# State space stage over groups of four tiles with split products and paired decays; expert blocks from two halves in turn

## The chip, the core and the metric

The kernel runs on one core of a Trainium2 chip. TensorE does the matrix products, VectorE and GpSimd elementwise work, ScalarE activations, SyncE and other queues issue DMAs; each follows its own list of instructions and waits on semaphores. The metric is the device time of one execution in microseconds, lower is better.

## What is computed

A small vision model in float32: 64 images of 37 tokens (one class token and 36 patches), 256 features. After the patch embedding come an attention layer, a layer of 8 experts in which each token goes to one, a Mamba2 (state space) layer, and a layer of 8 experts in which each token goes to two. Of the state space layer the part that the change touches is this:

```python
zxbcdt = x @ W_in                       # z: 512, xBC: 768, dt: 8
dt = softplus(dt + dt_bias)
xBC = silu(conv(xBC, 4 taps along the tokens) + conv_b)
xs, Bm, Cm = xBC[:512], xBC[512:640], xBC[640:]
h = h * exp(dt * A) + dt * x * B;  y = h @ C     # 8 heads, a scan over 37 tokens
y = (y + D_skip * xh) * silu(z)
y = y * rsqrt(mean(y * y) + EPS) * rms_w @ W_out
y = y + x;  g = y @ glu_w + glu_b;  y = y + a * sigmoid(gate)
y = layernorm(y) * ln_w + ln_b
# experts, W1[e]: 256 x 1024, W2[e]: 1024 x 256
out = silu(xn @ W1[e] + b1[e]) @ W2[e] + b2[e]
```

## The kernel before

**Tiles and steps.** The 2368 tokens lie in 22 tiles (`NT`) of 111 tokens, three images each. The state space stage is `mamba`. Each engine has a list of pairs (lag, function) and `run` goes through steps t = 0, 1, ...: in step t each function of the list, in its order, works on tile t - lag. The first steps are written out, and a loop over four steps at a time does the rest. Semaphores join the engines, so the lists set the order on each engine.

**What a tile does.** GpSimd copies the tile's transposed tokens to `m_xs`. TensorE's `project` makes the six chunks of 128 channels (12 products of 128x128 by 111 columns in full float32, each in several passes, L1227) into the two banks of `psC`, two chunks in a bank. ScalarE's `keep_raw` copies them to `m_raw`, `first_tap` makes the first convolution tap (L1326), VectorE's `convolve` adds three taps over six chunks (18 instructions, L1397), and `activate` applies silu (L1340). `gates` makes z (L1243), `turn_x` turns the convolved x and makes B by C (L1251, L1254). The decays: GpSimd's `spread` multiplies the step sizes into two parts of `m_R` (L1165, 111x888 each), TensorE's `sums(0)` and `sums(1)` (L1279) add them up for four heads at a time into the one bank `psSeg`, ScalarE's `decay` takes exp into `m_W` (L1358), and VectorE's `decayed` multiplies by G (L1417). TensorE's `heads` (L1211) multiplies `m_W` with the inputs into `psY` behind the `skip_term` (L1260). After it come gating, `turn_y` (L1268), `output` (L1295), `residual` (y1, L1424), `turn_y1` (L1235), `linear_unit` (L1288) and normalisation; GpSimd does the roots and the affine part (L1189 to L1196). The two sums of a tile lie well apart in TensorE's list.

**Ahead of it** `step_sizes` normalises the tokens, makes the step sizes and ends in a chain of short instructions on VectorE with three exp and logarithm calls of ScalarE in it (L1062 to L1066).

**The experts.** `Sparse.place` counts how many tokens each expert has and gives each expert whole blocks of 128 tokens, in the order of the experts: 26 blocks in the first expert layer and 44 in the second, the last of which may be empty. `Sparse.experts` goes through the blocks. Block b uses slot b mod 2 of the buffers of weights. SyncE's queue loads the first weights (1 MB, L1740), the second weights (1 MB, L1748) and the biases (L1741, L1755) of a block's expert; a load of weights is skipped where the slot holds that expert already (`cond=lacking`: the expert of b against that of b - 2). The first weights of block b can only be loaded once the hidden values of block b - 2 are kept. TensorE turns the block's tokens (L1788), makes the hidden values (`up`, 32 records at L1801) and the output (`down`, 24 products at L1814).

```python
return e, None if isinstance(b, int) and b < 2 else e != load(b - 2)
...
pe.wait_ge(w1_in[s], since(b, k, 32))
```

## Time and profile before

| What | Value |
|---|---|
| Median of 3 runs | 1666.54 us |
| Lowest and highest of them | 1662.55 and 1676.63 us |
| Profiled execution | 1663.82 us, span 1662.0 us |
| TensorE busy | 1362.2 us (82%) |
| VectorE busy | 1009.8 us (61%) |
| ScalarE busy | 850.1 us (51%) |
| GpSimd busy | 437.2 us (26%) |
| Granted TensorE clock, mean | 0.894 |
| DMA | 125.24 MB, mean 75 GB/s |

The span goes from the first to the last instruction. Busy times are of one profiled execution. The first expert stage lies from about 560 to 790 us, the step sizes end at 847, the state space stage lies from 847 to about 1213, and the second expert stage from 1290 to 1630. A granted clock of 1.00 is 2.4 GHz, one of 0.50 is 1.2 GHz.

### The profile page before, as it was taken

The page shows a single profiled execution, that of the slowest core. Times are in us where ns is not written, and L with a number is a line of the kernel's source. Part 1 is how long each engine was busy: PE and PEld are TensorE (multiplying, and loading weights), DVE is VectorE, ACT ScalarE, POOL GpSimd, SP SyncE. Part 2 cuts the span into 40 slices and gives each one's busy share as a digit, 9 for nine tenths or more (in the row PEclk, how much of TensorE's full clock was granted, in tenths as well). Part 3 has the DMA queues.
Part 4 walks back from the last instruction along what each step waited for, and adds up shares of the span by engine and source line. Part 5 has one row for each costly group of instructions (what it writes and reads, how often), then busy time and mean ns, then how long its engine had stood idle before and what let it go on. Part 6 is the DMA issues. An engine that isn't in the chain of part 4 may idle for free. (4 is left out here: it accounts for less than half of the span.)

```text
span 1662.0 us, 32615 instructions
## 1 busy us (share of the span) xinstructions
PE 1362.2 (82%) x10510; PEld 1219.4 (73%) x10510; DVE 1009.8 (61%) x1804; ACT 850.1 (51%) x1776; POOL 437.2 (26%) x516
## 2 busy tenths in 40 slices
PE   7789999999985298899367998988772699999991
PEld 5578888888864298898356776766562599999991
DVE  3535666655676444545656889989657355555555
ACT  0234444444431075676356766666341477777770
POOL 1310000000005122221323566656420122222224
PEclk9899999999995598999568989998986799999995
DMA  7300000000003276671200000000010544534416
GB/s 234 99 1 2 2 1 2 1 0 0 0 1 116 85 241 213 231 258 43 63 0 1 1 1 1 0 0 0 1 46 16 184 159 158 172 138 156 158 48 182
DMA packets 63058, 125.24 MB, mean 75 GB/s; under 512 B 19196, under 2 KB 46105, under 8 KB 55048
## 3 DMA queue, kind: packets, MB, share of 16 engines
q1 hardware_dynamic: 51376, 100.76, 18.6%
q0 software_dynamic: 6720, 18.36, 3.5%
q10 hardware_dynamic: 4888, 5.20, 0.9%
q8 instruction: 39, 0.64, 0.2%
q14 instruction: 35, 0.29, 0.1%
HBM read 189.47 MB, written 16.60 MB: 124 GB/s over the span
## 5 line engine op out<-in xcount | busy, mean ns | idle before, releaser
L1801 PE MATMUL ffn_ps<-ffn_xbT,ffn_w 128*128 128x128 f32 x2240 | 272.5, 282 | 23.9 <-DMA ffn_bias<-in_b 23.8
L1801 PEld LDWEIGHTS ffn_ps<-ffn_xbT,ffn_w 128*128 128x128 f32 x2240 | 265.4, 198 | 27.0 <-issue 26.9
L1867 DVE TENSOR_TENSOR ffn_hid_low<-ffn_hid,ffn_hid_high 128x1024 fp32r<-128x1024 f32 x70 | 85.8, 1225 | 233.1 <-ACT ffn_hid_high L1843 233.1
L1837 ACT ACTIVATE ffn_hid<-ffn_ps,ffn_bias 128x128 f32<-128x128 f32 x560 | 159.7, 369 | 120.9 <-PE ffn_ps L1801 120.8
L1872 DVE TENSOR_TENSOR ffn_w_low<-ffn_w,ffn_w_high 128x2048 fp32r<-128x2048 f32 x70 | 160.5, 2292 | 39.1 <-ACT ffn_w_high L1849 39.1
L1814 PE MATMUL ffn_ps<-ffn_w_high,ffn_hid_high 128*128 128x256 f32 x560 | 167.1, 298 | 12.6 <-issue 6.7
L1710 POOL DMA_INDIRECT ffn_y_rows<-ffn_yb,ffn_target x70 | 69.2, 989 | 373.4 <-DVE ffn_yb L1861 373.4
L1814 PE MATMUL ffn_ps<-ffn_w_low,ffn_hid_high 128*128 128x256 f32 x560 | 161.0, 288 | 0.0
L1814 PE MATMUL ffn_ps<-ffn_w_high,ffn_hid_low 128*128 128x256 f32 x560 | 161.0, 288 | 0.0
L1397 DVE SCALAR_TENSOR_TENSOR m_acc<-m_raw,conv_w,m_acc 128x111 f32<-128x111 f32 x396 | 151.1, 450 | 12.5 <-ACT m_acc L1326 11.0
L1849 ACT ACTIVATE ffn_w_high<-ffn_w 128x2048 fp32r<-128x2048 f32 x70 | 133.0, 1900 | 1.1 <-DMA ffn_w<-in_W 1.1
L1814 PEld LDWEIGHTS ffn_ps<-ffn_w_high,ffn_hid_high 128*128 128x128 f32 x560 | 109.9, 196 | 17.1 <-issue 16.6
L1814 PEld LDWEIGHTS ffn_ps<-ffn_w_high,ffn_hid_low 128*128 128x128 f32 x560 | 110.0, 196 | 0.0
L1814 PEld LDWEIGHTS ffn_ps<-ffn_w_low,ffn_hid_high 128*128 128x128 f32 x560 | 109.9, 196 | 0.0
L1701 POOL DMA_INDIRECT ffn_xb<-ffn_x_rows,ffn_source x70 | 68.3, 976 | 142.2 <-POOLq L96 103.4
L1227 PE MATMUL psC<-m_xs,wx 128*128 128x111 f32 x528 | 85.4, 329 | 18.6 <-DVE after_r L1379 12.5
L1227 PEld LDWEIGHTS psC<-m_xs,wx 128*128 128x128 f32 x528 | 81.1, 242 | 21.9 <-issue 14.3
L685 DVE TENSOR_REDUCE top<-psS 111x8 f32<-111x888 f32 x44 | 47.6, 1082 | 74.9 <-PE psS L578 74.9
L649 ACT ACTIVATE pT<-psT 111x444 f32<-111x444 f32 x88 | 47.5, 540 | 84.6 <-PE psT L589 84.3
L513 POOL CAST xh<-xT 128x444 fp32r (+1 forms) x11 | 6.1, 554 | 305.2 <-PE psP L536 303.1
L638 ACT ACTIVATE qk<-psP 128x444 f32<-128x444 f32 x88 | 47.7, 542 | 60.9 <-PE psP L536 59.6
L400 PE MATMUL psE<-tok_wT,patches 128*111 128x256 f32 x264 | 65.2, 402 | 13.1 <-DMA patches<-in_patchesT 11.8
(253 smaller groups left out, 3365.6 us busy)
## 6 DMA issues: line engine op xcount, KB each, us to landing
ffn_w<-in_W SPq DMA_DIRECT2D x140, 1024.0 KB
ffn_bias<-in_b SPq DMA_DIRECT2D x70, 128.0 KB
patches<-in_patchesT SPq DMA_DIRECT2D x22, 333.0 KB
ffn_yg<-ffn_y_rows SPq DMA_DIRECT2D x21, 288.0 KB, 5.1
ffn_x_rows<-xr SPq DMA_DIRECT2D x22, 111.0 KB
ffn_x_rows<-ln_xn SPq DMA_DIRECT2D x22, 111.0 KB
out<-h SPq DMA_DIRECT2D x7, 288.0 KB
ffn_xb<-ffn_x_rows,ffn_source POOLq DMA_INDIRECT x70, 3.7
```

What stands on the lines that cost most here:

```text
L400: mm = nc.tensor.matmul(psE[0:TT, k % 2, 0:D], patches[:, k, kc, :], wT[:, kc, :], start=kc == 0, stop=kc == KP - 1)
L638: nc.scalar.activation(qk[:, (k // 2) % 2, 2 * n:2 * n + 2, :], psP[:, n % 2, 0:4 * TT].rearrange("p (c t) -> p c t", c=2), ACT.Copy).then ...
L1227: mm = nc.tensor.matmul(psC[:, u % 2, half * TT:(half + 1) * TT], wx[:, kc, ch * 128:(ch + 1) * 128], xs[:, k, kc, :], start=kc == 0, stop ...
L1397: ins = nc.vector.scalar_tensor_tensor(out=dst, in0=src, scalar=conv_w[:, ch, tap:tap + 1], in1=dst, op0=ALU.mult, op1=ALU.add)
L1701: pool.indirect_dma_start(xb[:, b % 2, j, :], None, self.x_rows, bass.IndirectOffsetOnAxis(ap=self.source[:, at:at + 1], axis=0))\
L1710: pool.indirect_dma_start(self.y_rows, bass.IndirectOffsetOnAxis(ap=self.target[:, at:at + 1], axis=0), yb[:, d % 2, j, :], None).then_inc ...
L1801: mm = nc.tensor.matmul(ps1[:, (s * NU + u) % 4, q * BLOCK:(q + 1) * BLOCK], w1[:, s, kc, f * 128:(f + 1) * 128], xbT[:, s, kc, :], start= ...
L1814: mm = nc.tensor.matmul(ps2[:, (s * SUB + j) % 2, 0:D], x[:, s, f, j * 128:(j + 1) * 128], w[:, s, f, :], start=f + m == 0, stop=f == KF - ...
L1837: ins = nc.scalar.activation(hid[:, f, :], ps1[:, (s * NU + u) % 4, q * BLOCK:(q + 1) * BLOCK], ACT.Silu, bias=bias1[:, s, f:f + 1])
L1849: nc.scalar.activation(w2h[:, s, :, :], w2[:, s, :, :], ACT.Copy).then_inc(w2_high, 1)
L1867: nc.vector.tensor_tensor(hidl[:, k % 2, :, :], hid[:, :, :], hidh[:, k % 2, :, :].bitcast(F32), ALU.subtract).then_inc(hid_low, 1)
L1872: nc.vector.tensor_tensor(w2l[:, k % 2, :, :], w2[:, k % 2, :, :], w2h[:, k % 2, :, :].bitcast(F32), ALU.subtract).then_inc(w2_low, 1)
```

## The change

**Projection and convolution over groups.** The tiles form groups of four (`GT`, the last has two). The tokens and the weights of `project` are split into a high part of reduced precision and the rest (`m_x_high`, `m_x_low`, `wx_high`, `wx_low`), and a chunk of a group is made by three products for each half of the features, over 444 columns, in one bank of `psC`. In steps 0, 1 and 2 of a group two chunks are made, none in step 3. A unit is one filling of a `psC` bank by such a chunk or by the z of a tile, and the units go through the two banks in turn. `keep_x` copies a chunk to `m_raw` and makes the last tap in the same go from `psC` into `m_xbc`; VectorE adds the other three taps in place over 444 elements, and silu is applied in place over two chunks. The weights wx are loaded and split in `step_sizes`. GpSimd splits the tokens of a group one group ahead.

**Decays in pairs.** The four sums of two tiles stand in every second step of TensorE's list, and `decay` takes the four exps in one stretch. `m_W` has three slots instead of two. All that follows the convolution has one lag more. `run` gets `NT` as its fifth argument, so that all steps are written out.

**The experts.** `lanes` gives block b the place b/2 (b even) or half + (b - 1)/2 (b odd) in the list of places in the order of the experts, half being 13 and 22: slot 0 goes through the first half and slot 1 through the second. The loads of the biases are skipped like those of the weights.

The core of the diff:

```diff
+            pool.wait_ge(wx_high_done, 1)
+            nc.gpsimd.tensor_tensor(wx_low[:, :, :], wx[:, :, :], wx_high[:, :, :].bitcast(F32), ALU.subtract)\
+                .then_inc(wx_low_done, 1)
...
+            act.wait_ge(wx_in, 16)
+            nc.scalar.activation(wx_high[:, :, :], wx[:, :, :], ACT.Copy).then_inc(wx_high_done, 1)
             nc.scalar.activation(A_exp[0:TT], A_log[0:TT], ACT.Exp)
...
+    GT = 4
+    GROUPS = [(lo, min(GT, NT - lo)) for lo in range(0, NT, GT)]
+    NW = 3
...
+        def projected(t):
+            if t >= NT or t % GT > 2:
+                return []
+            last = min(2, GROUPS[t // GT][1] - 1)
+            return list(range(2 * (t % GT), KC if t % GT == last else 2 * (t % GT) + 2))
+        units = []
+        for t in range(NT + 4):
+            units += [("x", t // GT, ch) for ch in projected(t)]
+            if t >= 4:
+                units.append(("z", t - 4))
+        unit = {u: n for n, u in enumerate(units)}
...
-            def stationary(i, k):
-                reused(pool, z_filled, i, U)
-                through(pool, i, passed)
-                nc.gpsimd.tensor_copy(xs[:, k, :, :], xT[:, :, cols(i)]).then_inc(xs_done, 1)
+            def split(gi):
+                lo, n = GROUPS[gi]
+                if gi:
+                    pool.wait_ge(unit_filled, unit["x", gi - 1, KC - 1] + 1)
+                nc.gpsimd.tensor_copy(xh[:, :, 0:n * TT], xT[:, :, cols(lo, n)]).then_inc(xh_done, 1)
+                pool.wait_ge(xh_done, gi + 1)
+                nc.gpsimd.tensor_tensor(xl[:, :, 0:n * TT], xT[:, :, cols(lo, n)],
+                                        xh[:, :, 0:n * TT].bitcast(F32), ALU.subtract).then_inc(xs_done, 1)
+            def split_ahead(i, k):
+                if i % GT == GT - 1 and i // GT + 1 < len(GROUPS):
+                    split(i // GT + 1)
...
+            def free_unit(u):
+                if u >= 2:
+                    pe.wait_ge(unit_freed, u - 1)
             def project(i, k):
-                pe.wait_ge(xs_done, i + 1)
-                for u in range(NU):
-                    if u == 0:
-                        reused(pe, raw_kept, i, 1, NU, 0)
-                    elif u == 1:
-                        reused(pe, zs_done, i, 2)
-                    else:
-                        pe.wait_ge(raw_kept, i * NU + 1)
-                    for half in range(2):
-                        ch = 2 * u + half
-                        for kc in range(KD):
-                            mm = nc.tensor.matmul(psC[:, u % 2, half * TT:(half + 1) * TT],
-                                                  wx[:, kc, ch * 128:(ch + 1) * 128], xs[:, k, kc, :],
-                                                  start=kc == 0, stop=kc == KD - 1)
-                    mm.then_inc(xbc_filled, 1)
+                gi = i // GT
+                n = GROUPS[gi][1] * TT
+                for ch in projected(i):
+                    u = unit["x", gi, ch]
+                    pe.wait_ge(xs_done, gi + 1)
+                    free_unit(u)
+                    at = slice(ch * 128, (ch + 1) * 128)
+                    for kc in range(KD):
+                        for q, (w, x) in enumerate(((wx_high, xh), (wx_high, xl), (wx_low, xh))):
+                            mm = nc.tensor.matmul(psC[:, u % 2, 0:n], w[:, kc, at], x[:, kc, 0:n],
+                                                  start=kc + q == 0, stop=kc == KD - 1 and q == 2)
+                    mm.then_inc(unit_filled, 1)
...
-            def sums(hf):
-                def fn(i, k):
+            def sums(of, hf):
+                def fn(first, k):
+                    if first % 2:
+                        return
+                    i = first + of
                     if hf == 0:
                         pe.wait_ge(R_done, i * 2 + 2)
-                    if not (isinstance(i, int) and i * 2 + hf < 1):
+                    if i * 2 + hf:
                         pe.wait_ge(seg_exp, i * 2 + hf)
                     for n, r in enumerate(R):
                         mm = nc.tensor.matmul(psS[0:TT, 0:HH * TT], after_r[0:TT, :],
-                                              r[0:TT, k % 2, hf * HH:(hf + 1) * HH, :], start=n == 0, stop=n == 1)
+                                              r[0:TT, i % 2, hf * HH:(hf + 1) * HH, :], start=n == 0, stop=n == 1)
                     mm.then_inc(seg_filled, 1)
...
-            run(pe, NT, U, [(4, heads), (0, project), (6, turn_y1), (3, sums(0)), (1, gates), (3, turn_x),
-                            (5, turn_y), (3, sums(1)), (3, skip_term), (6, linear_unit), (5, output)])
+            run(pe, NT, U, [(5, heads), (0, project), (7, turn_y1), (4, gates), (4, sums(0, 0)), (4, turn_x),
+                            (4, sums(0, 1)), (6, turn_y), (4, sums(1, 0)), (4, skip_term), (4, sums(1, 1)),
+                            (7, linear_unit), (6, output)], NT)
...
-            def keep_raw(i, k):
-                reused(act, conv_tap, i, 2, 3, 0)
-                for u in range(NU):
-                    act.wait_ge(xbc_filled, i * NU + u + 1)
-                    for half in range(2):
-                        ins = nc.scalar.activation(
-                            raw[:, k % 2, 2 * u + half, :, PAD:],
-                            psC[:, u % 2, half * TT:(half + 1) * TT].rearrange("p (b t) -> p b t", b=PER), ACT.Copy)
-                    ins.then_inc(raw_kept, 1)
+            def keep_x(i, k):
+                gi = i // GT
+                images = GROUPS[gi][1] * PER
+                for ch in projected(i):
+                    u = unit["x", gi, ch]
+                    act.wait_ge(unit_filled, u + 1)
+                    if gi:
+                        act.wait_ge(conv_tap, taps_upto[gi - 1, ch])
+                    if gi > 1:
+                        act.wait_ge(skipped, (gi - 1) * GT)
+                    src = psC[:, u % 2, 0:images * TOK].rearrange("p (b t) -> p b t", b=images)
+                    nc.scalar.activation(raw[:, ch, 0:images, PAD:], src, ACT.Copy)
+                    nc.scalar.activation(xbc[:, gi % 2, ch, 0:images * TOK].rearrange("p (b t) -> p b t", b=images),
+                                         src, ACT.Identity, scale=conv_w[:, ch, 3:4], bias=conv_b[:, ch:ch + 1])\
+                        .then_inc(unit_freed, 1)
...
+                chunks = projected(i)
+                if chunks:
+                    gi = i // GT
+                    act.wait_ge(conv_tap, taps_upto[gi, chunks[0]])
+                    own = xbc[:, gi % 2, chunks[0]:chunks[-1] + 1, 0:GROUPS[gi][1] * TT]
+                    nc.scalar.activation(own, own, ACT.Silu).then_inc(xbc_done, 1)
...
-            def decay(hf):
-                def fn(i, k):
-                    if hf == 0:
-                        reused(act, y_filled, i, 2)
-                    act.wait_ge(seg_filled, i * 2 + hf + 1)
-                    nc.scalar.activation(W[0:TT, k % 2, hf * HH:(hf + 1) * HH, :],
-                                         psS[0:TT, 0:HH * TT].rearrange("p (j t) -> p j t", j=HH), ACT.Exp)\
-                        .then_inc(seg_exp, 1)
-                return fn
+            def decay(first, k):
+                if first % 2:
+                    return
+                for i in (first, first + 1):
+                    reused(act, y_filled, i, NW)
+                    for hf in range(2):
+                        act.wait_ge(seg_filled, i * 2 + hf + 1)
+                        nc.scalar.activation(W[0:TT, i % NW, hf * HH:(hf + 1) * HH, :],
+                                             psS[0:TT, 0:HH * TT].rearrange("p (j t) -> p j t", j=HH), ACT.Exp)\
+                            .then_inc(seg_exp, 1)
...
-            run(act, NT, U, [(0, keep_raw), (6, keep_y1T), (3, decay(0)), (2, activate), (1, gate), (5, keep_yT),
-                             (3, decay(1)), (4, square), (6, half_gate), (0, first_tap)])
+            run(act, NT, U, [(0, keep_x), (2, activate), (7, keep_y1T), (4, gate), (4, decay), (6, keep_yT),
+                             (5, square), (7, half_gate)], NT)
...
             def convolve(i, k):
-                dve.wait_ge(tap0_done, i + 1)
-                for tap in range(1, 4):
-                    if tap > 1:
-                        dve.wait_ge(conv_tap, i * 3 + tap - 1)
-                    for ch in range(KC):
-                        src = raw[:, k % 2, ch, :, tap:tap + TOK]
-                        dst = acc[:, k % 2, ch, :].rearrange("p (b t) -> p b t", b=PER)
-                        ins = nc.vector.scalar_tensor_tensor(out=dst, in0=src, scalar=conv_w[:, ch, tap:tap + 1],
-                                                             in1=dst, op0=ALU.mult, op1=ALU.add)
-                    ins.then_inc(conv_tap, 1)
+                chunks = projected(i)
+                if not chunks:
+                    return
+                gi = i // GT
+                images = GROUPS[gi][1] * PER
+                dve.wait_ge(unit_freed, unit["x", gi, chunks[-1]] + 1)
+                done = taps_upto[gi, chunks[0]] - 3 * len(chunks)
+                for tap in range(3):
+                    for n, ch in enumerate(chunks):
+                        if tap:
+                            dve.wait_ge(conv_tap, done + (tap - 1) * len(chunks) + n + 1)
+                        dst = xbc[:, gi % 2, ch, 0:images * TOK].rearrange("p (b t) -> p b t", b=images)
+                        nc.vector.scalar_tensor_tensor(out=dst, in0=raw[:, ch, 0:images, tap:tap + TOK],
+                                                       scalar=conv_w[:, ch, tap:tap + 1], in1=dst,
+                                                       op0=ALU.mult, op1=ALU.add).then_inc(conv_tap, 1)
...
-            run(dve, NT, U, [(4, heads), (1, convolve), (3, inputs), (3, decayed), (7, normalise), (6, linear_unit),
-                             (5, residual), (9, lambda i, k: moments.of(dve, i, k, h_done))])
+            run(dve, NT, U, [(5, heads), (1, convolve), (4, inputs), (4, decayed), (8, normalise), (7, linear_unit),
+                             (6, residual), (10, lambda i, k: moments.of(dve, i, k, h_done))], NT)
...
-                                             numbers[0:TT, 0:NB].unsqueeze(2).broadcast_to([TT, NB, E]), ALU.is_le))
+                                             lanes[0:TT, :].unsqueeze(2).broadcast_to([TT, NB, E]), ALU.is_le))
...
-                    sp.dma_start(bias1[:, s, :], b1[e]).then_inc(w1_in[s], 16)
+                    sp.dma_start(bias1[:, s, :], b1[e], cond=lacking).then_inc(w1_in[s], 16)
...
+    def lanes(choices):
+        blocks = (choices * IMAGES * TOK - E) // BLOCK + E
+        half = -(-blocks // 2)
+        order = [n // 2 + (n % 2) * half for n in range(blocks)]
+        return np.tile(np.array(order, np.float32), (128, 1))
```

Two places show how instructions move. TensorE in a steady step of the state space stage, from behind the projection on: before, the two sums stand one ahead of the gates and one behind turn_y (L1235 is turn_y1, L1279 the sums, L1243 the gates, L1251 and L1254 turn_x, L1268 turn_y, L1260 the skip term, L1288 the linear unit, L1295 the output).

```order
L1279 MATMUL psSeg<-m_R_high,after_r 111x444
L1279 MATMUL psSeg<-m_R_low,after_r 111x444
L1243 MATMUL psC<-wz,m_xs 111x512 x2
L1251 MATMUL psX<-ident,m_xbc 111x128 x4
L1254 MATMUL psCB<-m_xbc 111x111
L1268 MATMUL psR<-ident,m_y 128x111 x4
L1279 MATMUL psSeg<-m_R_high,after_r 111x444
L1279 MATMUL psSeg<-m_R_low,after_r 111x444
L1260 MATMUL psY<-m_skips,m_xbc 111x128 x4
L1288 MATMUL psU<-wglu,m_y1T 111x512 x2
L1295 MATMUL psR<-wout,m_yT 111x256 x4
```

After, the same place in an even step (L1303 gates, L1345 sums, L1312 and L1315 turn_x, L1330 turn_y, L1321 the skip term; the fourth sums, the linear unit and the output follow).

```order
L1303 MATMUL psC<-wz,xT 111x512 x2
L1345 MATMUL psSeg<-m_R_high,after_r 111x444
L1345 MATMUL psSeg<-m_R_low,after_r 111x444
L1312 MATMUL psX<-ident,m_xbc 111x128 x4
L1315 MATMUL psCB<-m_xbc 111x111
L1345 MATMUL psSeg<-m_R_high,after_r 111x444
L1345 MATMUL psSeg<-m_R_low,after_r 111x444
L1330 MATMUL psR<-ident,m_y 128x111 x4
L1345 MATMUL psSeg<-m_R_high,after_r 111x444
L1345 MATMUL psSeg<-m_R_low,after_r 111x444
L1321 MATMUL psY<-m_skips,m_xbc 111x128 x4
```

Four pairs of sums stand behind the gates, with turn_x, turn_y and the skip term between them; an odd step has none.

ScalarE in one steady step before (L1326 first taps, L1311 copies, L1319 y1T, L1358 exp, L1340 silu of the convolution, L1345 silu of z, L1350 yT, L1334 squares, L1366 tanh):

```order
L1326 ACTIVATE m_acc<-m_raw,conv_b,conv_w 128x111 x6
L1311 ACTIVATE m_raw<-psC 128x3x37 x6
L1319 ACTIVATE m_y1T<-psR 128x222
L1358 ACTIVATE m_W<-psSeg 111x444
L1340 ACT_TABLE_LOAD
L1340 ACTIVATE m_xbc<-m_acc 128x666
L1345 ACTIVATE m_zs<-psC 111x512
L1350 ACTIVATE m_yT<-psR 128x444
L1358 ACT_TABLE_LOAD
L1358 ACTIVATE m_W<-psSeg 111x444
L1334 ACTIVATE m_junk,m_ms<-m_y 111x512
L1366 ACTIVATE m_th<-m_glu 111x256
```

ScalarE after, from the exps of an even step through the whole step without projection (L1429 exp, L1418 yT, L1398 squares, L1436 tanh, L1407 silu of the convolution, L1392 y1T, L1413 silu of z):

```order
L1429 ACT_TABLE_LOAD
L1429 ACTIVATE m_W<-psSeg 111x444 x4
L1418 ACTIVATE m_yT<-psR 128x444
L1398 ACTIVATE m_junk,m_ms<-m_y 111x512
L1436 ACTIVATE m_th<-m_glu 111x256
L1407 ACT_TABLE_LOAD
L1407 ACTIVATE m_xbc<-m_xbc 128x888
L1392 ACTIVATE m_y1T<-psR 128x222
L1413 ACTIVATE m_zs<-psC 111x512
L1418 ACTIVATE m_yT<-psR 128x444
L1398 ACTIVATE m_junk,m_ms<-m_y 111x512
L1436 ACTIVATE m_th<-m_glu 111x256
```

Before, each step has two table loads; after, the two steps share two, one ahead of the exps and one ahead of silu, and tanh behind silu has none.

## Rows read from the trace of the kernel before

**Rows 1.** Busy us (and instructions) of engines in two stretches, PEclk, DMA share, GB/s

```profile
880.60:1152.10 271.50, 244.61 (x1416) 195.34 (x1416) 236.56 (x532) 175.50 (x407) 152.27 (x160) 0.91 0.00 1
...
573.00:784.00 211.00, 183.36 (x1484) 179.81 (x1484) 99.39 (x77) 142.27 (x287) 48.80 (x50) 0.93 0.61 207
```

**Rows 2.** Timeline of TensorE, one steady tile: start us, us, what [idle before]

```profile
1013.75 1.77 PE L1211 MATMUL psY<-m_xdt,m_W 111*111 111x64 f32 x16 [2.22 <-DVE m_W L1417]
1015.36 1.99 PE L1227 MATMUL psC<-m_xs,wx 128*128 128x111 f32 x16
...
1018.75 0.43 PE L1279 MATMUL psSeg<-m_R_high,after_r 111*111 111x444 f32 x1
...
1019.22 1.88 PE L1243 MATMUL psC<-wz,m_xs 128*111 128x512 f32 x4
1020.93 0.60 PE L1251 MATMUL psX<-ident,m_xbc 128*111 128x128 f32 x4
...
1021.88 0.43 PE L1279 MATMUL psSeg<-m_R_high,after_r 111*111 111x444 f32 x1
...
1022.36 1.04 PE L1260 MATMUL psY<-m_skips,m_xbc 128*111 128x128 f32 x8
1023.23 1.88 PE L1288 MATMUL psU<-wglu,m_y1T 128*111 128x512 f32 x4
1024.95 1.89 PE L1295 MATMUL psR<-wout,m_yT 128*111 128x256 f32 x8
1029.18 1.98 PE L1211 MATMUL psY<-m_xdt,m_W 111*111 111x64 f32 x16 [2.34 <-DVE m_W L1417]
```

**Rows 3.** Timeline of TensorE: first projection, heads of tiles 0, 17 and 21

```profile
851.42 5.33 PE L1227 MATMUL psC<-m_xs,wx 128*128 128x111 f32 x24 [12.50 <-DVE after_r L1379]
...
880.64 3.25 PE L1211 MATMUL psY<-m_xdt,m_W 111*111 111x64 f32 x16 [3.41 <-DVE m_W L1417]
...
1136.38 3.24 PE L1211 MATMUL psY<-m_xdt,m_W 111*111 111x64 f32 x16 [2.51 <-DVE m_W L1417]
...
1187.86 1.68 PE L1211 MATMUL psY<-m_xdt,m_W 111*111 111x64 f32 x16
```

**Rows 4.** Timeline of VectorE: a convolution early on, another, and m_W, in steady state

```profile
865.68 4.75 DVE L1397 SCALAR_TENSOR_TENSOR m_acc<-m_raw,conv_w,m_acc 128x111 f32<-128x111 f32 x18 [1.21 <-ACT m_acc L1326]
...
1002.59 9.14 DVE L1397 SCALAR_TENSOR_TENSOR m_acc<-m_raw,conv_w,m_acc 128x111 f32<-128x111 f32 x18
...
1012.54 1.15 DVE L1417 TENSOR_TENSOR m_W<-m_W,m_G 111x444 f32<-111x444 f32 x2
```

**Rows 5.** Timeline of GpSimd: the first of the two spreads of a tile

```profile
1007.29 1.67 POOL L1165 TENSOR_TENSOR m_R_high<-upto,dA_high 111x888 fp32r<-111x888 f32 x1 [0.59 <-PE psSeg L1279]
```

**Rows 6.** Groups by form, 850 to 1200 us: busy us, mean ns | idle

```profile
L1326 ACT ACTIVATE m_acc<-m_raw,conv_b,conv_w 128x111 f32<-128x111 f32 x132 | 51.1, 466 | 0.0
...
L1358 ACT ACT_TABLE_LOAD x22 | 28.2, 1283 | 0.4
...
L1358 ACT ACTIVATE m_W<-psSeg 111x444 f32<-111x444 f32 x44 | 23.8, 541 | 1.0 <-PE psSeg L1279 0.4
...
L1340 ACT ACTIVATE m_xbc<-m_acc 128x666 f32<-128x666 f32 x22 | 16.7, 760 | 0.2
```

**Rows 7.** Waits of TensorE in either expert stage: us, times, longest

```profile
PE ffn_ps L1801 <- DMA ffn_bias<-in_b: 14.5, 6, 3.8
...
PE ffn_ps L1801 <- DMA ffn_bias<-in_b: 9.3, 6, 2.3
```

**Rows 8.** Timelines of the expert stages: TensorE after waits, the load queue

```profile
653.59 6.18 PE L1801 MATMUL ffn_ps<-ffn_xbT,ffn_w 128*128 128x128 f32 x32 [3.80 <-DMA ffn_bias<-in_b]
...
703.14 3.83 PE L1801 MATMUL ffn_ps<-ffn_xbT,ffn_w 128*128 128x128 f32 x32 [1.75 <-DMA ffn_bias<-in_b]
...
1385.57 0.08 SPq L1740 DMA_DIRECT2D ffn_w<-in_W  x1
...
1391.43 0.33 SPq L1740 DMA_DIRECT2D ffn_w<-in_W  x1
```

105 lines of the change are left out of this document (63 added, 42 removed).

## Prediction, made before the changed kernel ran

> **What bounds the kernel now.** The stretches of time give the frame. From the first product of the heads to the 19th (880.6 to 1152.1 us) VectorE is busy for 236.6 of 271.5 us and TensorE for 244.6, at a granted clock of 0.91; in the first expert stage TensorE is busy for 183.4 of 211 us [rows 1]. The timeline of one steady tile then shows which of two busy engines sets the step. TensorE's heads start at 1013.75 and 1029.18, a step of 15.4 us, with a wait of 2.2 to 2.3 us for VectorE's m_W ahead of each; without that wait and 0.3 us for m_raw the tile holds 12.8 us of TensorE at full clock [rows 2]. VectorE has no gap that counts: 9.14 us of it are the 18 convolution instructions, which take 4.75 us where GpSimd stands still [rows 4]. GpSimd's two spreads, the first 1.67 us long and the second like it, lie in the longer stretch [rows 5], so VectorE waits for them and for the affine steps some 4.4 us per tile. VectorE is the bound, TensorE is 2.5 us behind it, ScalarE is behind both. Over the stage 17 steps (heads of tile 0 to tile 17) take 255.7 us, 15.05 each, the last four 51.5 us, and 29.2 us pass from the first projection to the first heads [rows 3].
>
> In both expert stages TensorE is the bound. What it waits for with blocks under way is the load of the first weights with the bias: 14.5 us in six waits and 9.3 us in six [rows 7]. After a long one the next 32 products run at a lower clock: 6.18 us against 3.83 [rows 8].
>
> **The convolution.** 18 instructions over 111 elements per tile become 18 over 444 per four tiles. A two-input instruction over 444 elements takes about 0.58 us in a row (two in 1.15) [rows 4], so I take 0.6: 10.8 us per four tiles, against 19.0 (four times 4.75). Per step of the new order: 3.6 us in three steps of four, none in the fourth. With 6.2 to 7.2 us of other work per tile (15.3 less 9.14, and less the short waits on tanh) VectorE has about 40 us per four tiles unblocked.
>
> **The projection.** 12 full-precision products of 111 columns per tile (some 3.0 us, from 1015.36 to 1018.75 less the 0.3 wait and the small transposes) [rows 2] become 36 one-pass products of 444 columns per four tiles. Such a pair for the sums takes 0.47 us [rows 2], so 0.2 to 0.235 each; I take 0.2, 1.2 us per chunk, 2.4 us in three steps of four. Per tile 3.0 becomes 1.8, and the mean content of a step 11.6 us.
>
> **ScalarE.** Twelve short instructions per tile (a first tap is 0.47 us) become twelve long ones per four tiles. From 444 elements at 0.54 us and 666 at 0.76 [rows 6] a copy is 0.45 and a tap with scale and bias about 0.67 in a row: 1.12 us per chunk, which also is what frees the psC bank. Table loads of 1.28 us go from two per tile to two per two tiles: in the order of instructions an odd step runs silu and tanh without a load.
>
> **The pairs, where a wait comes in.** All four sums of two tiles stand in the even step and share the one bank psSeg; each waits for the exp before it. I walk an even step from its heads, at full clock, by the rows: heads to 1.6, two chunks to 4.0, small transposes 4.1, gates 4.2 to 5.9, first sums 6.4, turn_x 7.0. ScalarE meanwhile keeps two chunks (2.9 to 5.2), activates 888 elements (6.1), y1T (6.4), gate (7.0), loads the exp table (8.3), exp (8.8). The second sums can start at 8.9: 1.9 us of wait. turn_y ends at 9.7, third sums wait for the exp that ends at 10.0, then 10.6; skip term 11.5, fourth sums 12.0, linear unit 13.7, output 15.5. An even step is 15.5 us. Behind the waiting sums stand turn_y, the skip term, the linear unit and the output of TensorE; behind these residual and the next turn_y1. An odd step with a projection has no sums: 11.3. The odd step without (every fourth) has 8.8 us on TensorE, but the tile's y1 comes late out of the even step before, and then VectorE has 7 us plus 3.6 of convolution to do before the next heads: I take 10. Four steps: 15.5 + 11.3 + 15.5 + 10 = 52.3. The clock takes its share: TensorE's busy time per tile before was 244.6/18 = 13.6 against 12.8 at full clock, 0.8 us per tile [rows 1, 2]; the even steps keep a wait of about 2 us like the one that stood ahead of the heads, so I keep it: 3.2 us. 55.5 us per four steps, 13.9 each.
>
> GpSimd's locks can add to that. In the odd steps one conversion and one subtraction per four tiles come to its spreads. Below, nothing is added, as the blocked VectorE has room in the even steps; above, 4 us per four steps, as two blocks of 1.5 us and the split all fall into the step without projection. I take nothing, since VectorE's 40 us leave 15 of 55 free, and keep 4 for the range.
>
> **Ramp, tail, setup.** First heads: six chunks, then 10.8 us of convolution, an activation, one even step's exp chain; about 24 us instead of 29.2 although the lag is one more: -5. The last four heads steps had no projection before either; two even at 13 and two odd at 10 make 46 instead of 51.5: -5.5. In the step sizes ScalarE now copies 1536 elements (0.76 at 666 and about 1 ns per further element: 1.6 us) straight ahead of the chain that waits for its exp: +1.6. The subtraction of 1536 on GpSimd lies beside VectorE's chain. The memset shrinks, but the first split (two instructions of 888, each up to 1.67) stands ahead of the first product: +0.4 net, -1 to +3. The load of 768 KB runs beside the 32 us of that stage.
>
> **The experts.** On the load queue an issued load takes 0.33 us and a skipped one 0.08 [rows 8]. Read so over all 70 blocks, 31 first-weight loads are issued (16 and 15) and as many second-weight ones. They give the sizes of the experts: 2, 3, 3, 3, 3, 3, 2, 7 blocks and 1, 4, 8, 6, 2, 9, 4, 10. Before, each change of expert reloads both slots in two blocks that follow each other, and the wait is on the second, whose 1 MB shares the queues with the second weights. With two lanes of 13 and of 22 blocks 9 loads remain in each stage. Changes in blocks that follow each other remain at 3/4 and 9/10 in the first stage and at 25/26 in the second; the single ones (13, 16, 22 and 10, 17, 38, 42) are like the first of a pair before, mostly without a wait. So two waits of 2.5 us and one of 1.5 remain of 23.8: -17, and four slow runs of 32 products (about 1.4 to 2.4 us each, sum 7) become one or two: -5. Together -22, from -14 (each pair waits for 4 us and one single in two for 1) to -27.
>
> **Sum.** 17 steps at 13.9 are 236.3 instead of 255.7: -19.4; ramp -5, tail -5.5, setup +2, experts -22: -50. From the profiled execution's 1663.8 us (span 1662.0) that is 1614; the median of the runs is 1666.5, 0.2% above it.
>
> **Rivals.**
> *The lock keeps VectorE the bound.* Every spread blocks one convolution instruction in every step, as 9.14 against 4.75 us shows for now [rows 4, 5]; then the four steps take 59.5, the stage's 17 steps 252.9 and the total is 1614 + 17, 1631, up to 1645 with the dear end of the experts and of the setup. Against it: only three steps of four hold a convolution, and it is half as long. The Trainium skill (SBUF — State Buffer, "Who interferes with whom") says that a VectorE instruction with two SBUF inputs and a GpSimd one that reads SBUF exclude each other for the whole instruction, the later one blocking fully; the stretch of 9.14 us agrees. By that rule the longer tap instructions also hold GpSimd longer, which speaks against the change.
> *The clock holds and the exp wait is shorter.* ScalarE ahead of its walk by 1 us and no low clock: 50 per four steps, 212 for 17: 1590; with the cheap experts 1585.
> *The experts gain nothing,* since the wait is the transfer's own length rather than two sharing the queues: then each of 18 loads waits as before, -50 + 13: about 1627.
> *Slower.* The exp chain grows until the pair costs more than the two steps it replaces (30.1 us). With 11 for the odd step that needs an even step above 19, a further 3.5 us of wait, and 22.8 to eat the experts' gain as well. That could come if the gate in the even step waits for a psC bank behind a late tap and the table load goes after it. Even steps of 24 would give about 1675 (17 steps of 17.5).
>
> **Chances.** Forecast 0.50 (1600 to 1628), lock 0.22 (1625 to 1645), clock and short wait 0.17 (1583 to 1600), experts without gain 0.07 (1620 to 1640), slower 0.04. The range of 8 in 10 is 1590 to 1640. About 1% (16 us) is what a measurement of this kernel can tell from no change: faster by more than that 0.93, within it 0.04, slower 0.03.
>
> **What would show it.** Right: heads starts alternate between 15 to 16.5 and 10 to 12.5 us; the second sums of a pair wait about 2 us for the exp, and the wait of the heads for m_W is gone but in the step without projection; tap instructions about 0.6 us; 22 table loads fewer; 18 loads of 1 MB of each weight and about 6 us of waits for the bias in sum. Wrong: taps of which many take 1.5 to 2 us and heads that wait for m_W in each step (lock), waits for ffn_bias at single loads (experts), or a granted clock below 0.88 in the stage.

## The result, and the profile after

The changed kernel takes 1627.3 us (median of 4 runs, 1623.2 to 1627.9) where the kernel before, on the same chip, takes 1667.6; the ratio is 0.9747, with a 95% interval of 0.9702 to 0.9792. A second chip gave 1626.6 us and 0.9786 [0.9751, 0.9821]. The change is 2.1 to 2.5% faster. The forecast was 1614 us, 13 us too low, in a range of 1590 to 1640. The profiled execution took 1627.3 us (span 1625.5; before 1662.0).

The page of the changed kernel: busy time by engine, the queue that loads the weights, then the groups of the first expert product (its columns: busy us, mean ns, then idle time ahead of it and its releaser) and of the convolution.

```profile
PE 1333.5 (82%) x10198; PEld 1182.4 (73%) x10198; DVE 945.2 (58%) x1516; ACT 790.5 (49%) x1558; POOL 450.4 (28%) x507
...
q1 hardware_dynamic: 32656, 66.46, 12.8%
...
L1878 PE MATMUL ffn_ps<-ffn_xbT,ffn_w 128*128 128x128 f32 x2240 | 266.6, 278 | 1.1 <-DMA ffn_bias<-in_b 1.1
...
L1472 DVE SCALAR_TENSOR_TENSOR m_xbc<-m_raw,conv_w,m_xbc 128x444 f32<-128x444 f32 (+1 forms) x108 | 65.2, 675 | 5.5 <-ACT m_xbc L1385 5.5
```

The wait for the bias is 1.1 us in all, where [rows 7] have 14.5 and 9.3. The 396 convolution instructions of 151.1 us are 108 of 65.2 us. The queue of the weights moves 66.46 MB instead of 100.76.

Where the time went is read from the same points as in [rows 3]: the timeline of TensorE at the first projection and at the heads of tiles 0, 17 and 21.

```profile
838.18 0.71 PE L1288 MATMUL psC<-m_x_high,wx_high 128*128 128x444 f32 x1 [16.62 <-DVE after_r L1449]
...
870.07 3.11 PE L1270 MATMUL psY<-m_xdt,m_W 111*111 111x64 f32 x16
...
1109.19 1.68 PE L1270 MATMUL psY<-m_xdt,m_W 111*111 111x64 f32 x16
...
1160.19 1.68 PE L1270 MATMUL psY<-m_xdt,m_W 111*111 111x64 f32 x16
```

| stretch | before | after | difference | forecast |
|---|---|---|---|---|
| start to first projection (first expert stage, setup) | 851.4 | 838.2 | -13.2 | |
| first projection to heads of tile 0 | 29.2 | 31.9 | +2.7 | -5 |
| heads 0 to 17 | 255.7 | 239.1 | -16.6 | -19.4 |
| heads 17 to 21 | 51.5 | 51.0 | -0.5 | -5.5 |
| heads 21 to end (second expert stage) | 474.1 | 465.3 | -8.8 | |
| experts and setup together | | | -22.0 | -20 |
| the other three | | | -14.4 | -30 |

The first and the last stretch hold more than the experts. Cut where TensorE starts its first and its last product of either expert layer, they are:

| stretch | before | after | difference | forecast |
|---|---|---|---|---|
| start to first product of the first expert layer | 581.0 | 583.9 | +2.9 | |
| from there to its last product | 207.5 | 186.8 | -20.7 | |
| from there to first projection (setup) | 62.9 | 67.5 | +4.6 | +2 |
| heads 21 to first product of the second expert layer | 116.2 | 115.8 | -0.4 | |
| from there to its last product | 321.5 | 310.3 | -11.2 | |
| from there to end | 36.5 | 39.1 | +2.6 | |
| the two expert layers together | | | -31.9 | -22 |

So the experts gave 10 us more than the first table shows. The setup took 2.6 us more than forecast, and 5.1 us lie in three stretches whose work the change leaves as it was. Executions differ by that much: the first of these stretches is 578.8 to 587.2 us long in the traces of this case.

The stretches of time, as in [rows 1] (span, busy us of PE, PEld, DVE, ACT and POOL, granted clock, DMA share, GB/s): the 17 steps and four steady ones.

```profile
870.07:1109.19 239.12, 207.03 (x1094) 154.62 (x1093) 167.03 (x275) 118.06 (x216) 148.25 (x142) 0.94 0.00 1
965.28:1023.77 58.49, 49.49 (x261) 36.51 (x260) 42.27 (x70) 28.18 (x51) 40.08 (x38) 0.94 0.00 1
```

The two expert layers from first to last product, before:

```profile
581.00:788.50 207.50, 186.51 (x1504) 183.39 (x1504) 99.81 (x77) 141.88 (x286) 47.05 (x48) 0.94 0.59 199
1304.00:1625.50 321.50, 305.62 (x2549) 300.68 (x2548) 169.13 (x131) 239.33 (x484) 82.41 (x84) 0.98 0.44 145
```

After:

```profile
583.90:770.70 186.80, 179.82 (x1505) 177.29 (x1504) 99.84 (x77) 141.89 (x286) 47.07 (x48) 0.98 0.38 130
1276.00:1586.40 310.40, 303.63 (x2549) 299.71 (x2548) 169.17 (x131) 239.60 (x484) 82.45 (x84) 0.98 0.28 94
```

The same products keep TensorE busy for 6.7 and 2.0 us less, and the rest, 14.0 and 9.1 us, are waits that are gone.

In the four steady steps VectorE is busy for 42.3 of 58.5 us: it is no longer the bound. TensorE is busy for 49.5, so 9.0 us per four steps are waits. The four steps, from the starts of the heads (965.28, 980.74, 992.94, 1008.40, 1023.77), take 15.5, 12.2, 15.5 and 15.4 us; the forecast was 15.5, 11.3, 15.5 and 10. The second is 0.9 over, with a wait of 0.76 us for y1 in it. Most of the miss is in the fourth, the step without projection. TensorE's timeline there:

```profile
1008.40 1.68 PE L1270 MATMUL psY<-m_xdt,m_W 111*111 111x64 f32 x16
1014.40 0.63 PE L1295 MATMUL psR<-ident,m_y 111*128 111x111 f32 x2 [4.32 <-DVE m_y L1499]
1014.83 3.62 PE L1303 MATMUL psC<-wz,xT 128*111 128x512 f32 x4
1018.24 0.80 PE L1312 MATMUL psX<-ident,m_xbc 128*111 128x128 f32 x4
```

turn_y1 waits 4.32 us for y1 (L1499), and behind the pause the gates take 3.62 us instead of 1.9, at the lower clock (granted 0.50 from 1014.00 to 1018.30, 1.00 in the three steps before). What VectorE did meanwhile, and then GpSimd:

```profile
1003.03 1.62 DVE L1492 TENSOR_TENSOR m_W<-m_W,m_G 111x444 f32<-111x444 f32 x1 [0.59 <-ACT m_W L1429]
1007.78 0.81 DVE L1525 TENSOR_SCALAR m_nrm<-m_y,m_mv,m_rs 111x256 f32<-111x256 f32 x1 [3.13 <-POOL m_rs L1241]
...
1009.67 1.53 DVE L1509 SCALAR_TENSOR_TENSOR m_th<-m_th,m_glu 111x256 f32<-111x256 f32 x1 [0.48 <-ACT m_th L1436]
1011.23 2.02 DVE L1514 SCALAR_TENSOR_TENSOR m_y<-m_th,m_y 111x256 f32<-111x256 f32 x1
...
1013.86 0.48 DVE L1499 SCALAR_TENSOR_TENSOR m_y<-psR,m_ms,xn 111x256 f32<-111x256 f32 x1
```

```profile
1002.50 1.67 POOL L1222 TENSOR_TENSOR m_R_high<-upto,dA_high 111x888 fp32r<-111x888 f32 x1 [8.27 <-PE psSeg L1345]
1004.13 2.05 POOL L1222 TENSOR_TENSOR m_R_low<-upto,dA_low 111x888 fp32r<-111x888 f32 x1
...
1007.19 0.55 POOL L1241 TENSOR_TENSOR m_rs<-m_rs,mhalf 111x1 f32<-111x1 f32 x1
...
1009.99 0.93 POOL L1209 CAST m_x_high<-xT 128x888 fp32r<-128x888 f32 x1
1011.00 1.97 POOL L1211 TENSOR_TENSOR m_x_low<-xT,m_x_high 128x888 fp32r<-128x888 f32 x1
```

In an even step the second sums free m_R_high late (they end at 1002.4), GpSimd spreads (to 1006.2) and only then takes the short roots m_rs. VectorE's m_nrm stands in wait for them for 3.13 us with the linear unit and y1 queued behind it; then GpSimd's affine steps and its split run beside L1509 and L1514, which take 1.53 and 2.02 us (L1514 takes 0.42 a step later). Together y1 comes some 5.8 us later than it would: 3.13, and 2.7 for the two instructions, each of which takes 0.42 us where GpSimd leaves it alone.

The ramp, +2.7 instead of -5, has a wait of its own: VectorE's 18 convolution instructions in a row, and GpSimd and TensorE beside them.

```profile
843.41 10.74 DVE L1472 SCALAR_TENSOR_TENSOR m_xbc<-m_raw,conv_w,m_xbc 128x444 f32<-128x444 f32 x18 [5.49 <-ACT m_xbc L1385]
```

```profile
847.82 7.11 POOL L1209 CAST m_x_high<-xT 128x888 fp32r<-128x888 f32 x1 [8.35 <-PE psC L1288]
...
856.98 0.74 PE L1288 MATMUL psC<-m_x_high,wx_high 128*128 128x444 f32 x1 [9.22 <-POOL m_x_low L1211]
```

The conversion that takes 0.93 us at 1009.99 takes 7.11 here. TensorE has the second group's projection ahead of the first tile's gates in its order, and stands for 9.22 us.

### The profile page after: what moved, and what is told of

The parts are those of the page before. It is cut to its first block and busy times, and to the rows that moved or that the text cites. A ratio compares the mean times of both kernels' runs of the same rounds, so it can differ in the third digit from the quotient of the medians.

```text
span 1625.5 us, 31292 instructions
## 1 busy us (share of the span) xinstructions
PE 1333.5 (82%) x10198; PEld 1182.4 (73%) x10198; DVE 945.2 (58%) x1516; ACT 790.5 (49%) x1558; POOL 450.4 (28%) x507
## 3 DMA queue, kind: packets, MB, share of 16 engines
q1 hardware_dynamic: 32656, 66.46, 12.8%
## 5 line engine op out<-in xcount | busy, mean ns | idle before, releaser
L1878 PE MATMUL ffn_ps<-ffn_xbT,ffn_w 128*128 128x128 f32 x2240 | 266.6, 278 | 1.1 <-DMA ffn_bias<-in_b 1.1
L1878 PEld LDWEIGHTS ffn_ps<-ffn_xbT,ffn_w 128*128 128x128 f32 x2240 | 260.7, 195 | 1.5 <-issue 1.5
L1777 POOL DMA_INDIRECT ffn_xb<-ffn_x_rows,ffn_source x70 | 68.3, 976 | 144.0 <-POOLq L96 103.0
L640 ACT ACTIVATE qk<-psP 128x444 f32<-128x444 f32 x88 | 47.7, 542 | 62.1 <-PE psP L538 60.9
L1920 ACT ACTIVATE ffn_hid_high<-ffn_hid 128x1024 fp32r<-128x1024 f32 x70 | 74.1, 1059 | 2.2
L402 PE MATMUL psE<-tok_wT,patches 128*111 128x256 f32 x264 | 63.9, 396 | 12.8 <-DMA patches<-in_patchesT 11.5
L291 PE MATMUL ln_psT<-ident,ln_xn 111*128 111x111 f32 x132 | 30.8, 326 | 50.0 <-DVE ln_xn L281 40.5
L1472 DVE SCALAR_TENSOR_TENSOR m_xbc<-m_raw,conv_w,m_xbc 128x444 f32<-128x444 f32 (+1 forms) x108 | 65.2, 675 | 5.5 <-ACT m_xbc L1385 5.5
```

The source lines that it names most:

```text
L402: mm = nc.tensor.matmul(psE[0:TT, k % 2, 0:D], patches[:, k, kc, :], wT[:, kc, :], start=kc == 0, stop=kc == KP - 1)
L640: nc.scalar.activation(qk[:, (k // 2) % 2, 2 * n:2 * n + 2, :], psP[:, n % 2, 0:4 * TT].rearrange("p (c t) -> p c t", c=2), ACT.Copy).then ...
L1472: nc.vector.scalar_tensor_tensor(out=dst, in0=raw[:, ch, 0:images, tap:tap + TOK], scalar=conv_w[:, ch, tap:tap + 1], in1=dst, op0=ALU.mul ...
L1777: pool.indirect_dma_start(xb[:, b % 2, j, :], None, self.x_rows, bass.IndirectOffsetOnAxis(ap=self.source[:, at:at + 1], axis=0))\
L1878: mm = nc.tensor.matmul(ps1[:, (s * NU + u) % 4, q * BLOCK:(q + 1) * BLOCK], w1[:, s, kc, f * 128:(f + 1) * 128], xbT[:, s, kc, :], start= ...
L1920: nc.scalar.activation(hidh[:, s, :, :], hid[:, :, :], ACT.Copy).then_inc(hid_high, 1)
```

## The experiments

The theory that the runs test: the experts give the forecast 22 us; the state space stage gives half, since y1 is late behind GpSimd's spreads and split. The rivals: the two parts of the change help each other or hide each other's gain; the pairs of decays cost more than they bring; y1 is late for another reason.

**The parts by themselves.** The kernel before with the experts' part alone (the lanes and the bias loads on condition):

```diff
-                    sp.dma_start(bias1[:, s, :], b1[e]).then_inc(w1_in[s], 16)
+                    sp.dma_start(bias1[:, s, :], b1[e], cond=lacking).then_inc(w1_in[s], 16)
...
-                                             numbers[0:TT, 0:NB].unsqueeze(2).broadcast_to([TT, NB, E]), ALU.is_le))
+                                             lanes[0:TT, :].unsqueeze(2).broadcast_to([TT, NB, E]), ALU.is_le))
```

> The kernel before with only the expert part of the change (two lanes of blocks, bias loads skipped with the weights). If the prediction's account holds, the experts give 22 us and the stage of the state space layer the rest: 1645 us (1641 to 1649), with TensorE's waits for the bias load at 1 to 6 us in place of 23.8. Rival: most of the difference between before and after comes from the state space stage, and this one is at 1655 or above.

Measured 1634.6 us beside 1663.0, ratio 0.982 [0.9771, 0.987]: 28.4 us less, and 6 below the 1641 to 1649 that were expected. The trace agrees that 22 was too low: from first to last product the two layers take 187.7 and 311.2 us, 30.1 less than before. From the first projection to the heads of tile 21 it takes 336.4 us, as before. TensorE's waits for the bias fall from 23.8 us to 2.2:

```profile
PE ffn_ps L1804 <- DMA ffn_bias<-in_b: 2.2, 2, 2.0
```

With the bias loads on condition alone (the first pair of lines of the diff and its twin for the second bias):

> The kernel before with one half of the expert part: the bias loads are skipped where the slot holds the expert, the blocks keep their order, so 31 loads of 1 MB of each weight stay. Theory, that the wait is two loads sharing the queues: no more than 3 us faster (1663 or above), waits for the bias still above 18 us. Rival, that the small bias transfers behind the large ones made the wait: 15 us or more faster.

Measured 1657.2 us, 0.9971 [0.994, 1.0003]: 5.8 us less where at most 3 were expected, in an interval from 10 us less to no change. The waits are still twelve, the longest 2.6 us:

```profile
PE ffn_ps L1801 <- DMA ffn_bias<-in_b: 18.4, 12, 2.6
```

So most of the gain is the alternation, which leaves fewer loads and sets them apart (which of the two matters more, no run separates); the small loads on their own are worth 5 of the 23.8 us of waits. The changed kernel with the experts' part undone (`order = list(range(blocks))`, no `cond` on the bias loads):

> The changed kernel with the expert part undone (blocks in the order of the experts, bias loads always). With the two parts independent, 1627 + 22 = 1649 us (1645 to 1653), the waits for the bias back at about 24 us. If the parts help each other (the weights wx now load elsewhere, so the first expert stage is changed as well), the sum of the two parts misses the whole by more than 4 us.

Measured 1655.1 us, 0.9958 [0.9926, 0.999]: 7.9 us less than before, 2 to 12 by the interval, and above the 1645 to 1653 that were expected. The waits for the bias are back, at 23.0 us. 28.4 and 7.9 make 36.3, and the whole change gained 36.9 on a second chip (1663.6 to 1626.6): within what these intervals allow, the experts and the stage add up. In the trace the stage itself, from the first projection to the heads of tile 21, takes 320.9 us instead of 336.4. The setup takes some of that back: from the last product of the first expert layer to the first projection 68.3 us pass, 66.6 to 68.3 in all nine traces with groups of four, and 62.9 to 63.5 in the three with the stage as it was before.

**Which of the stage's two parts brings it.** The groups without the pairs:

```diff
-            run(pe, NT, U, [(5, heads), (0, project), (7, turn_y1), (4, gates), (4, sums(0, 0)), (4, turn_x),
-                            (4, sums(0, 1)), (6, turn_y), (4, sums(1, 0)), (4, skip_term), (4, sums(1, 1)),
+            run(pe, NT, U, [(5, heads), (0, project), (7, turn_y1), (4, sums(0)), (4, gates), (4, turn_x),
+                            (6, turn_y), (4, sums(1)), (4, skip_term),
                             (7, linear_unit), (6, output)], NT)
...
-            run(act, NT, U, [(0, keep_x), (2, activate), (7, keep_y1T), (4, gate), (4, decay), (6, keep_yT),
-                             (5, square), (7, half_gate)], NT)
+            run(act, NT, U, [(0, keep_x), (7, keep_y1T), (4, decay(0)), (2, activate), (4, gate), (6, keep_yT),
+                             (4, decay(1)), (5, square), (7, half_gate)], NT)
```

with this beside it, for comparison on one chip:

> The changed kernel itself, on the chip of the next three, so that small differences between its variants can be read on one chip. No theory is at stake: 1623 to 1631 us, ratio to before near 0.975, steps of 15.5, 15.4, 15.5 and 12.2 us again.

> The changed kernel with the decays as before: half of a tile's sums ahead of its gates and half behind turn_y, each tile by itself, every tile with its exp table load, 22 loads more. Theory A (the pairs take table loads off ScalarE, which is not the bound, and pay for that with two waits of 1.6 and 0.34 us per even step; the gain of the change comes from the grouping): without pairs those 3.9 us per four steps go, no y1 is late out of an even step with all the work in it, the steps are even at 12.5 to 13.5, and the total is 1600 to 1618. Theory B (without the pairs the exp chain of every tile, with its two table loads, is what TensorE waits for once more): steps of 14.5 to 15.5, total 1632 to 1650. The point between them is the 14.1 us per step of the changed kernel.

Measured 1626.6 us for the changed kernel and 1654.1 (0.9945 [0.9921, 0.997]) without the pairs, a little above theory B's 1650 as well. Theory A falls. The 17 steps take 256.0 us, as many as before the change, with TensorE busy for 211.7 of them and VectorE for 167.7; no engine is the bound. What holds the tile is y1, in most steps (waits of TensorE from 870 to 1180 us, then VectorE's for m_rs):

```profile
PE psR L1295 <- DVE m_y L1493: 42.5, 16, 6.3
PE psY L1270 <- DVE m_W L1486: 10.1, 8, 3.4
DVE m_nrm L1519 <- POOL m_rs L1241: 32.0, 16, 3.1
```

VectorE waits here for m_rs as it does in the changed kernel, for the roots stand behind GpSimd's spreads in this run too.

Pairs without groups, in two forms. First groups of one tile, with the split products:

```diff
-    GT = 4
+    GT = 1
+    NX = 6
...
-        xbc = sb("m_xbc", [128, 2, KC, GT * TT], c=c)
+        xbc = sb("m_xbc", [128, NX, KC, GT * TT], c=c)
```

> The changed kernel with groups of one tile instead of four: each tile's six chunks are projected, kept and convolved by themselves (split products of 112 columns, 18 convolution instructions over 111 elements per tile as before), while the decays stay in pairs and the experts' blocks alternate. With the run without pairs, which left grouping alone and had steps of 18.9, 15.2, 14.3 and 14.1 us (62.5 per four tiles against 58.5), this fills the other corner. Theory A (neither part gains alone: without groups VectorE has its 13 us per tile back and is the bound as in the kernel before, waiting for the spreads): 17 steps take 248 to 258 us, total 1634 to 1648. Theory B (the pairs carry the whole gain): 17 steps take 236 to 243 us, total 1622 to 1630.

Measured 1683.0 us, 1.0113 [1.0076, 1.015], slower than before, with 277.7 us for the 17 steps: beyond what either theory gave. The 36 split products of 112 columns per tile follow each other every 0.11 us, over 4 us per tile, where 12 full-precision ones took 3.0; so this run held a cost that is neither part's. Without it, and without GpSimd's split:

```diff
-                        for q, (w, x) in enumerate(((wx_high, xh), (wx_high, xl), (wx_low, xh))):
-                            mm = nc.tensor.matmul(psC[:, u % 2, 0:n + 1], w[:, kc, at], x[:, gi % 2, kc, 0:n + 1],
-                                                  start=kc + q == 0, stop=kc == KD - 1 and q == 2)
+                        mm = nc.tensor.matmul(psC[:, u % 2, 0:n], wx_high[:, kc, at].bitcast(F32),
+                                              xT[:, kc, cols(i)], start=kc == 0, stop=kc == KD - 1)
```

> As the run of pairs alone (groups of one tile, decays in pairs, the experts' new order), but with the projection in full-precision products of the high weights with the tokens: 12 per tile as in the kernel before, not 36 split ones of 112 columns, of which that run's trace has one every 0.11 us, over 4 us per tile. GpSimd has no split. It leaves out the low part of the projection's weights, which changes values and not the work. This is the clean corner: against the kernel with only the experts' part (1634.6 us, 17 steps in 255.5) it differs by the pairs and the later lag, against the changed one by the groups. Theory A (the pairs alone gain little, since 18 convolution instructions per tile meet the spreads and VectorE stays the bound): 17 steps take 248 to 258 us, total 1630 to 1642. Theory B (the pairs alone carry most of the 16 us, and the 1683 us of the run before was the price of the split products of 112 columns): 17 steps take 236 to 245 us, total 1620 to 1629.

Measured 1645.5 us, 0.9873 [0.9842, 0.9905]; the 17 steps take 256.5 us, within theory A's 248 to 258, while the total is above its 1642 since the ramp takes 35.5. But the bound is not theory A's VectorE:

```profile
873.79:1130.34 256.55, 229.39 (x1334) 175.61 (x1332) 190.17 (x502) 144.30 (x367) 150.31 (x133) 0.97 0.00 1
```

TensorE is busy for 229.4 of 256.6 us and VectorE for 190.2; the steps alternate between 16.8 and 13.2 us, and 1.55 and 0.34 us of each even step are waits of the sums for the exp. All with the experts' part, this makes the table, with the median, the 17 steps, and the stage from the first projection to the heads of tile 21:

| | single decays | decays in pairs |
|---|---|---|
| single tiles | 1634.6 us, 255.5, 336.4 | 1645.5, 256.5, 343.8 |
| groups of four | 1654.1, 256.0, 349.5 | 1626.6, 237.5, 321.2 |

The stage is the steadiest of these numbers: 322.0, 321.2 and 320.9 us in three traces of the changed stage, 336.4, 336.4 and 334.5 in three of the stage before. By it neither part alone gains anything: the pairs cost 7.4 us and the groups 13.1, nearly all of it in the ramp and the last four steps, and both together save 15.2. In the medians the groups alone are 20 us slower and both together 8 us faster, while the 11 us of the pairs alone are not clear of the intervals. Alone, the pairs free VectorE and leave TensorE its 12.8 us per tile and the waits for the exp; alone, the groups free TensorE and VectorE and leave the waits for y1. Of the 18 us that both together save in the 17 steps the longer ramp (28.9 to 32.7) takes 3.9 back. Groups alone with GpSimd's roots ahead of its spreads were not run, so that the groups need the pairs is shown only for GpSimd's order as it is.

**Where the missing 14 us are.** GpSimd's order changed, roots and affine steps first:

```diff
-            run(pool, NT, U, [(0, split_ahead), (2, spread), (6, inverse_rms), (8, inverse_deviation), (9, affine)],
+            run(pool, NT, U, [(6, inverse_rms), (8, inverse_deviation), (9, affine), (0, split_ahead), (2, spread)],
```

> The changed kernel with another order on GpSimd: roots and affine part first in each step, split and spreads last. Theory: in a step without projection turn_y1 waits 4.3 us for y1 because y1's chain waits for m_rs behind the spreads of the even step; with m_rs early that wait falls to under 1.5 us and the steps without projection from 15.4 to about 11 us, 5 of them in the stage: 15 to 20 us faster, about 1609. Rival: VectorE's y1 chain is late because GpSimd's split blocks its instructions; then they are blocked in another place and the gain is below 6 us.

Measured 1617.0 us, 0.9737 [0.9689, 0.9785], on another chip than the changed kernel and with an interval that overlaps both of its own; 15 to 20 us less were expected. Its trace spans 1614.2 us, 11 less than the changed kernel's, but only 6.3 of them lie in the stage (315.7 against 322.0). The step without projection falls to 9.9 us, the 10 of the forecast, and the last four take 46.2 us, the 46 of the forecast. But the 17 steps still take 237.6: the even ones grow to 17.0 and 19.5, since y1 of the next tile is now late by 2.20 us, and the gates behind it take 3.52 us at the lower clock:

```profile
964.67 0.41 PE L1295 MATMUL psR<-ident,m_y 111*128 111x111 f32 x2 [2.20 <-DVE m_y L1499]
964.92 3.52 PE L1303 MATMUL psC<-wz,xT 128*111 128x512 f32 x4
```

The wait for m_rs alone, by moving its user behind y1 on VectorE:

```diff
-            run(dve, NT, U, [(5, heads), (1, convolve), (4, inputs), (4, decayed), (8, normalise), (7, linear_unit),
-                             (6, residual), (10, lambda i, k: moments.of(dve, i, k, h_done))], NT)
+            run(dve, NT, U, [(5, heads), (1, convolve), (4, inputs), (4, decayed), (7, linear_unit),
+                             (6, residual), (8, normalise), (10, lambda i, k: moments.of(dve, i, k, h_done))], NT)
```

> The changed kernel with one VectorE step moved: normalise (m_nrm, which waits up to 3.13 us for m_rs, itself behind GpSimd's spreads) stands behind the linear unit and the residual that writes y1, no longer ahead of them. Theory: that wait is what makes y1 late and TensorE wait 4.3 us in the step without projection; behind y1 it hits nobody, that step falls from 15.4 to 11 to 12.5 us and, as nothing of VectorE's other work moves back, the even steps stay at 15.5: four steps 55 to 56 instead of 58.5, total 1612 to 1618. Rival (as where GpSimd's order was changed): the step falls and the next even one grows by as much, or GpSimd's block of VectorE (1.5 and 2.0 us instead of 0.43 each) keeps y1 late by itself: 1622 to 1628.

Measured 1622.9 us, 0.9747 [0.971, 0.9785], 3.7 us below the changed kernel's 1626.6, on another chip: too little to tell apart, and the rival's 1622 to 1628 rather than the theory's 1612 to 1618. The step without projection takes 13.6 us, not 11 to 12.5, and the even step behind it 18.6 to 20.3. The trace shows that the wait for m_rs made y1 late, and what takes its place. TensorE, then VectorE, in the step without projection:

```profile
1017.20 0.41 PE L1295 MATMUL psR<-ident,m_y 111*128 111x111 f32 x2 [0.66 <-DVE m_y L1499]
...
1028.45 2.59 PE L1270 MATMUL psY<-m_xdt,m_W 111*111 111x64 f32 x16 [3.79 <-DVE m_W L1492]
```

```profile
1018.50 7.27 DVE L1472 SCALAR_TENSOR_TENSOR m_xbc<-m_raw,conv_w,m_xbc 128x444 f32<-128x444 f32 x6
```

The wait for y1 is 0.66 instead of 4.32 us. But VectorE now comes to its convolution at 1018.50, when GpSimd is in its split (from 1016.58) with two spreads to follow, and six instructions that take 3.63 us elsewhere take 7.27; the heads wait 3.79 us for m_W.

The ramp: the tokens' parts in two buffers, the kept gate activations in two slots to make room, and each split three steps earlier.

```diff
...
-                if i % GT == GT - 1 and i // GT + 1 < len(GROUPS):
+                if i % GT == 0 and i // GT + 1 < len(GROUPS):
```

> The changed kernel with the tokens' parts in two buffers and each group's split three steps earlier (the kept gate activations get two slots instead of four to make room). Theory: the 9.2 us that TensorE waits before the first heads come from a conversion that GpSimd starts beside 18 convolution instructions in a row on VectorE; split earlier, it lies before them. From the first projection to the first heads 31.9 becomes 23 to 27 us, the rest of the stage stays within 2 us, and the total falls by 5 to 9 to 1618 to 1622. Rival: the first heads wait for VectorE's own chain (the 18 instructions, m_xdt, m_W) anyway and the 9 us only change their name: less than 2 us gained.

Measured 1623.3 us, 0.9777 [0.9747, 0.9807], 3.3 below the changed kernel in the same comparison, with overlapping intervals, and a little above the 1618 to 1622 expected. From first projection to first heads 28.8 us pass instead of 32.7: -3.9, less than the 5 to 9 expected. TensorE no longer waits for m_x_low, but the convolution has become the later one, 15.01 instead of 10.74 us, as GpSimd's spreads and split now run beside it:

```profile
841.46 15.01 DVE L1472 SCALAR_TENSOR_TENSOR m_xbc<-m_raw,conv_w,m_xbc 128x444 f32<-128x444 f32 x18 [6.10 <-ACT m_xbc L1385]
```

Both moves with a third, turn_y1 behind the gates, the first sums and turn_x:

> The changed kernel with three moves: GpSimd takes the roots and the affine steps ahead of its split and spreads, the split in two buffers three steps earlier, and turn_y1 behind gates, first sums and turn_x on TensorE (keep_y1T behind gate on ScalarE). Theory: with the first move alone the step without projection fell to 9.9 us but the next even ones grew to 17.0 and 19.5 by a wait of 2.2 us for y1 and the low clock behind it; with gates in front of turn_y1 that wait is covered, and even steps return to 15.5 to 16.5: four steps 53 to 55 instead of 58, the ramp 5 to 9 us less, together 1592 to 1602. Rival: the linear unit, which needs y1T, then waits instead, and the even steps keep 17 to 19: 1606 to 1611, by the ramp alone.

Measured 1630.5 us, 0.9803 [0.9773, 0.9834], not to be told from the changed kernel's 1626.6, where 1592 to 1602 or 1606 to 1611 were expected. Steps are 17.7, 13.3, 17.7 and 9.5 us. y1T now comes late from ScalarE, behind the gate, and the exp table load behind it, so that the second sums of each pair wait 2.30 us instead of 1.6, with the low clock after:

```profile
1005.72 0.45 PE L1345 MATMUL psSeg<-m_R_high,after_r 111*111 111x444 f32 x1 [2.30 <-ACT m_W L1429]
```

And the two moves without the third:

> The changed kernel with GpSimd's order changed (roots and affine steps ahead of split and spreads) and the split in two buffers three steps earlier, without the move of turn_y1. The two gains lie in different stretches (the last four steps and two odd ones; the ramp), so they should add: ramp 28 to 29 us, 17 steps 235 to 238, the last four 46, total 1610 to 1617. Rival: the earlier split meets the taps of a full step and lengthens even steps, as in the run of three moves (17.7): 1622 to 1630.

Measured 1606.7 us (6 runs, 1603.9 to 1610.0), 0.9657 [0.9621, 0.9693], below the interval of the changed kernel and better than the 1610 to 1617 expected: 20 us less than the change, 58 less than before. The ramp is as expected (28.8) and the last steps take 47.7 instead of 46, but the 17 steps take 226.9 us, not 235 to 238: with the split out of the step without projection, even steps stay at 15.5 to 18 and odd ones fall to 11.3 and 9.1. TensorE's waits from 870 to 1140 us:

```profile
PE psSeg L1345 <- ACT m_W L1429: 19.4, 20, 1.7
PE psR L1295 <- DVE m_y L1499: 5.6, 6, 1.9
```

The two moves do more than add: the stage from first projection to the heads of tile 21 takes 303.4 us, 18 less than the changed kernel's, where the order alone saves 6 and the split alone 5. The late y1 had two sources, and either kept it late when the other was gone. With the order alone the split still stands ahead of the spreads in the step without projection, and a spread beside L1514 stretches it to 1.77 us ahead of the next y1; with the split alone the wait for m_rs stays, 3.12 us, and the spreads still stretch L1514 to 1.77. With both moves L1514 takes 0.42 us there and y1 is waited for 0.80 us. That is read from the traces; the size of what they do together, 10 us in the 17 steps, is measured.

## Why the prediction missed

The time lies in the range, 13 us above the forecast, but the terms missed by more and in opposite directions: the stage gave 15.5 us less than forecast and the experts 9.9 more. That the total came as near as it did is in part luck.

- **The experts (-22) gave 31.9 us,** beyond the -27 of the good end. The mechanism held and both of its terms were too small. TensorE's waits within the two layers fell by 23.1 us where 17 were counted; those for the bias fell by 22.7, to 1.1 where 6.5 were to remain. TensorE's busy time for the same products fell by 8.7 us where 5 were counted, with the granted clock of the first layer at 0.98 instead of 0.94: the runs of 32 products of 5.2 to 6.2 us behind a wait for the bias, three in the first layer and one in the second, are gone. The count of loads held: 26 loads of 1 MB fewer and 52 bias loads of 128 KB fewer are 34.1 MB, and the queue moved 34.3 less.
- **The even step (15.5) held**, walk and waits: 1.6 and 0.34 us for the exp where about 2 were forecast. Table loads are 21 fewer (23 instead of 44; forecast 22).
- **The odd step with a projection (11.3) was 12.2**: 0.9 too low, once in four steps, by the same late y1 (a wait of 0.76 us).
- **The step without projection failed.** "the tile's y1 comes late out of the even step before ... I take 10." It took 15.4. The prediction saw y1 as late and priced only VectorE's own work behind it. What it left out is what GpSimd does in between: m_rs behind two spreads (3.13 us), and the split and affine steps beside L1509 and L1514 (2.7 us more), and the lower clock behind the pause (1.7). It is this sentence that failed too: "I take nothing, since VectorE's 40 us leave 15 of 55 free, and keep 4 for the range." Free time of VectorE in the mean did not help, as the blocks fell on the instructions ahead of y1. With both GpSimd causes taken away the step took 9.1 us. Four steady steps took 58.5 us instead of 55.5: 5.4 more here, 0.9 more in the step above, and the 3.2 kept for the clock, which the even steps did not spend, back. The first four steps, 52.0 us while the pipe fills, gave 3.5 back, and the seventeenth, an odd one of 12.3 us counted at the mean of 13.9, gave 1.6, so that the 17 steps missed by only 2.8.
- **The ramp (24) was 31.9.** The 10.8 us of convolution in the forecast are there, 10.74; the step that failed is that nothing was said of what GpSimd does beside them. Its conversion stood for 7.11 us and the projection of group 1 with it.
- **The last four heads (46) were 51.0**, for the same late y1; with GpSimd's order changed they took 46.2.
- **The setup (+2) was +4.6.** Which of its terms was too small no run separates.
- **The lock rival** had the right mechanism with the wrong victim. Convolutions of six took 3.63 us unblocked in the steady state of the changed kernel; the instructions of GpSimd beside them stood instead (a spread of 5.61 us). What GpSimd blocked was L1509 and L1514, the instructions ahead of y1, and that came back to TensorE. The rule of the Trainium skill that the prediction cited ("SBUF — State Buffer", "Who interferes with whom"), that the later of two such instructions blocks fully, fits that a conversion of 0.93 us, begun 4.4 us after the row of 18, stood. It does not fit how long: blocked for one instruction of 0.6 us it would have taken some 1.5, and it took 7.11, to the end of the row. Nor does it fit the spread of 5.61 us, whose record begins 0.44 us before the row of six. The measured times decide.

Sum of the spans: 31.9 of 22 for the experts; in the stage 14.4 of 29.9, short by 7.7 in the ramp, 5 in the last steps and 2.8 between; setup 4.6 of 2; 5.1 more where the work is the same. To rounding that is the 36.5 between the spans, of 50 forecast. The stage was forecast too short because every unblocked price of VectorE was taken and no wait for GpSimd.

What stays open is which engine pays when a row of VectorE's instructions and one of GpSimd's meet: in the ramp VectorE kept its pace for 18 instructions once and was held to 15.01 us another time.

## What to carry to other kernels

When a change gives an engine room, ask not how much it has in the mean but which instruction stands ahead of the one that the bound engine waits for next, and on which other engine that one waits: here a root of 0.55 us behind two spreads of 1.7 and 2.0 cost VectorE a wait of 3.13 us. Put short instructions that others wait for ahead of long ones that have slack, and take both causes of a late value away together: one at a time saved 5 to 6 us of the stage, both saved 18. And test the parts of a change in all four corners: neither of two parts alone gained anything here.

## What the runs showed of the hardware that was not expected

A row of VectorE instructions with two inputs can hold off a GpSimd instruction for as long as the row lasts, not for one instruction: 7.11 us instead of 0.93 beside 18 of them, 5.61 instead of 1.7 beside six (1015.18 to 1018.81). A sum of 111x1 for a root, 0.19 us elsewhere, took 4.13 beside six (at 985.98).

```profile
1014.74 5.61 POOL L1222 TENSOR_TENSOR m_R_low<-upto,dA_low 111x888 fp32r<-111x888 f32 x1
```

Products of the split parts follow each other every 0.11 us at 112 columns and every 0.20 at 444: splitting a product into three pays at 444 columns (2.4 us for two of the six chunks of four tiles, so 1.8 us per tile) and costs at 112 (over 4 us per tile), against 3.0 us per tile in full precision.
